# Where the causal mask of the attention scores is applied: mask matmuls on the score tiles, or GpSimd selects on the tiles of exponentials

### Which function is being tuned?

```python
def _L0_attn_ref(x, W_q, W_dkv, W_uk, W_uv, W_o, ln_gamma, ln_beta):
    q = (x @ W_q).reshape(b, t, 16, 16).transpose(0, 2, 1, 3)
    ...
    q = apply_rope(q)
    k = apply_rope(k)
    scores = jnp.einsum('bhqd,bhkd->bhqk', q, k) / jnp.sqrt(jnp.float32(HEAD_DIM))
    causal = jnp.tril(jnp.ones((t, t), dtype=bool))
    scores = jnp.where(causal[None, None], scores, -jnp.inf)
    attn = jax.nn.softmax(scores, axis=-1)
    out = jnp.einsum('bhqk,bhkd->bhqd', attn, v)
    ...

x = _layernorm(x + _L0_attn_ref(x, ...))          # causal, t = 4096
x = _layernorm(x + _L0_ffn_ref(x, ...))
x = _layernorm(x + _L1_attn_ref(x, ...))          # not causal
x = _layernorm(x + _L1_ffn_ref(x, ...))
```

### Which lines change?

The score tiles get no mask matmuls any more. Once the four exponentials of a diagonal key tile are there, GpSimd sets their 128 x 128 squares above the diagonal to zero in place, all four heads in one `affine_select` of 128 x 512 elements, and the value matmuls of these tiles wait for it. The mask of the row maxima stays as it was.

```diff
--- before.py
+++ after.py
@@ -656,6 +656,10 @@
     for u in range(UNITS):
         n_key.append(n_key[-1] + keys(u))
     per_key = n_key[-1]
+
+    def last_score(u, kt):
+        return place[u][plan[u].index(("score", kt, GH - 1))]
+
     NEG = GH * QT
     HV = HD + 1
 
@@ -681,7 +685,7 @@
         rden = sb("rden", [P, QT, GH])
         if causal:
             pick = sb("pick", [P, 2, P], BF16)
-            band = sb("band", [P, 2, 2, P], BF16)
+            band = sb("band", [P, 2, P], BF16)
 
         ones_set = core.sem(pre + "ones_set")
         k_got = core.pair(pre + "k_got")
@@ -698,6 +702,8 @@
         max_taken = core.sem(pre + "max_taken")
         neg_steps = core.sem(pre + "neg_steps")
         neg_set = core.sem(pre + "neg_set")
+        masked = core.sem(pre + "masked")
+        tile_here = core.sem(pre + "tile_here")
         NEG_STEPS = 3
 
         ring = lambda at: ps[:, (0, 1, 7)[at % 3], :]
@@ -715,10 +721,17 @@
 
                             pool.affine_select(out=pick[rows, m], in_=pick[rows, m], compare_op=ALU.not_equal, fill=1.0,
                                                base=m * HALF, pattern=[[-1, P]], channel_multiplier=1).then_inc(ones_set, 1)
-                            pool.affine_select(out=band[rows, m, 0], in_=band[rows, m, 0], compare_op=ALU.is_ge, fill=MASKED,
+                            pool.affine_select(out=band[rows, m], in_=band[rows, m], compare_op=ALU.is_ge, fill=MASKED,
                                                base=m * HALF, pattern=[[-1, P]], channel_multiplier=1).then_inc(ones_set, 1)
-                            pool.affine_select(out=band[rows, m, 1], in_=band[rows, m, 1], compare_op=ALU.is_ge, fill=MASKED,
-                                               base=-m * HALF, pattern=[[1, P]], channel_multiplier=-1).then_inc(ones_set, 1)
+                    pool.wait_ge(ones_set, 10)
+                    with pool.Fori(0, 2) as gp:
+                        for u in range(UNITS):
+                            for kt in range(keys(u) - QT, keys(u)):
+                                pool.wait_ge(emptied, gp * per_ring + last_score(u, kt) + 4)
+                                pool.sem_inc(tile_here, 1)
+                                square = probs[:, (n_key[u] + kt) % PBUFS, :, width(u, kt):width(u, kt) + P]
+                                pool.affine_select(out=square, in_=square, compare_op=ALU.is_ge, fill=0.0, base=0,
+                                                   pattern=[[0, GH], [1, P]], channel_multiplier=-1).then_inc(masked, 1)
 
             @block.sync
             def _(sp):
@@ -777,9 +790,9 @@
 
             @block.tensor
             def _(pe):
-                def add_band(dst, b, kind, m):
+                def add_band(dst, b, m):
                     rows = slice(b * HALF, (b + 1) * HALF)
-                    return pe.matmul(dst, pick[rows, m], band[rows, m, kind], start=False, stop=(m == 1))
+                    return pe.matmul(dst, pick[rows, m], band[rows, m], start=False, stop=(m == 1))
 
                 def take_max(i, u, at, pair):
                     j, qt, c = maxima(u)[i]
@@ -794,7 +807,7 @@
                     if diagonal:
                         for m in range(2):
                             for b in range(2):
-                                mm = add_band(bank(b)[:, qt * P:wide], b, 0, m)
+                                mm = add_band(bank(b)[:, qt * P:wide], b, m)
                     mm.then_inc(max_scored, 1)
 
                 def turn_max(count, at):
@@ -803,7 +816,7 @@
 
                 pe.sem_inc(values_done, PBUFS)
                 if causal:
-                    pe.wait_ge(ones_set, 14)
+                    pe.wait_ge(ones_set, 10)
                 pe.wait_ge(k_got[0], 96)
                 pe.wait_ge(q_got[slot_of(0)], 96)
                 for n, (w, i) in enumerate(before_loop):
@@ -828,14 +841,10 @@
                             if what == "score":
                                 _, kt, h = step
                                 b, j = half_of(h)
-                                diagonal = causal and kt >= nk - QT
                                 lo = width(u, kt)
                                 rows = slice(b * HALF, b * HALF + MROWS)
                                 mm = pe.matmul(ring(at)[:, lo:QB], K[rows, u // NQB, j, kt * P:(kt + 1) * P],
-                                               Q[rows, slot_of(u), j, lo:QB], start=True, stop=not diagonal)
-                                if diagonal:
-                                    for m in range(2):
-                                        mm = add_band(ring(at)[:, lo:lo + P], b, 1, m)
+                                               Q[rows, slot_of(u), j, lo:QB], start=True, stop=True)
                                 mm.then_inc(scored, 1)
                             elif what == "max":
                                 w, i = step[1:]
@@ -852,8 +861,10 @@
                             elif what == "values":
                                 v, kt, part = step[1:]
                                 if part == 0:
-                                    last = place[v][plan[v].index(("score", kt, GH - 1))]
-                                    pe.wait_ge(emptied, gp * per_ring + last + 4)
+                                    if causal and kt >= keys(v) - QT:
+                                        pe.wait_ge(masked, gp * (UNITS * QT) + v * QT + kt - (keys(v) - QT) + 1)
+                                    else:
+                                        pe.wait_ge(emptied, gp * per_ring + last_score(v, kt) + 4)
                                     if kt == 0:
                                         pe.wait_ge(out_kept, now + 1)
                                 lo = max(width(v, kt), part * (QB // 2))
```

### What did one profiled run look like?

The page is one execution under the profiler, slowest core; times in us unless marked ns, Lnnn a source line. Parts: engine busy times, 40 slices in busy tenths (PEclk is TensorE's granted clock), DMA queues, the critical chain, the costliest instruction groups (busy, mean ns, idle before and its releaser), DMA issues. The chain is left out here.

```text
span 5625.6 us, 124341 instructions
## 1 busy us (share of the span) xinstructions
PE 5083.1 (90%) x43370; PEld 2099.0 (37%) x43370; DVE 4706.6 (84%) x5375; ACT 3734.9 (66%) x7102; POOL 218.3 (4%) x278
## 2 busy tenths in 40 slices
PE   7589999999999588767999999999999999999686
PEld 4233434433434255432333333333333333333332
DVE  3578888789889689738999999999999999999635
ACT  2067787677777311123888888888888888888331
POOL 3100000000000000130000000000000000000201
PEclk8589999999999799986999999999999999999886
DMA  4421020020020100070200011000200002000000
GB/s 124 100 27 21 11 41 10 11 41 8 11 41 11 27 12 11 16 199 14 41 5 7 5 20 26 7 5 8 38 8 8 4 6 40 8 5 5 8 0 30
DMA packets 131642, 142.86 MB, mean 25 GB/s; under 512 B 64650, under 2 KB 99402, under 8 KB 129098
## 3 DMA queue, kind: packets, MB, share of 16 engines
q1 hardware_dynamic: 131050, 134.90, 11.7%
HBM read 86.84 MB, written 46.66 MB: 24 GB/s over the span
## 5 line engine op out<-in xcount | busy, mean ns | idle before, releaser
L917 DVE TENSOR_REDUCE att_mx<-ps 128x2 f32<-128x1024 f32 (+2 forms) x3335 | 3897.6, 1192 | 345.7 <-PE ps L792 269.1
L898 ACT ACTIVATE att_probs<-ps 128x512 f32<-128x512 f32 (+3 forms) x6400 | 3388.9, 583 | 699.8 <-PE ps L834 265.1
L861 PE MATMUL ps<-att_probs,att_V 128*17 128x256 f32 (+1 forms) x25088 | 1968.0, 388 | 19.5 <-issue 19.5
L834 PE MATMUL ps<-att_Q,K 50*128 50x512 f32 (+3 forms) x6400 | 1685.2, 494 | 48.3 <-ACT att_probs L898 24.9
L792 PE MATMUL ps<-K,att_Q 48*128 48x512 f32 x6670 | 1464.0, 420 | 143.8 <-DMA K<-khi_scratch 85.2
L834 PEld LDWEIGHTS ps<-att_Q,K 50*128 50x128 f32 x6400 | 652.4, 185 | 1403.2 <-ACT att_probs L898 1328.9
L861 PEld LDWEIGHTS ps<-att_probs,att_V 128*17 128x17 f32 x25088 | 427.0, 96 | 1084.5 <-issue 629.5
L792 PEld LDWEIGHTS ps<-K,att_Q 48*128 48x128 f32 x6670 | 671.6, 194 | 232.2 <-DVE att_mx L917 137.8
L878 ACT ACTIVATE att_negT<-ps 32x128 fp32r<-32x128 f32 x66 | 16.6, 252 | 235.4 <-PE ps L802 235.4
L1172 PE MATMUL ps<-wguT,mlp_xqT 128*128 128x512 f32 (+1 forms) x384 | 168.0, 589 | 0.5 <-DVE mlp_h L1275 0.2
L782 PE MATMUL ps<-att_band,att_pick 64*128 64x128 bf16 x2080 | 162.6, 224 | 0.0
(11 more groups left out here) (211 smaller groups left out, 2420.6 us busy)
## 6 DMA issues: line engine op xcount, KB each, us to landing
K<-khi_scratch SPq DMA_DIRECT2D x40, 512.0 KB, 17.3
att_Q<-qhi_scratch SPq DMA_DIRECT2D x272, 64.0 KB, 2.4
att_V<-v_scratch SPq DMA_DIRECT2D x10, 1088.0 KB, 33.5
K<-klo_scratch SPq DMA_DIRECT2D x20, 512.0 KB, 17.3
v_scratch<-proj_vpad SPq DMA_DIRECT2D x16, 544.0 KB, 3.9
att_Q<-qlo_scratch SPq DMA_DIRECT2D x136, 64.0 KB, 2.3
att_Q<-att_negT SPq DMA_DIRECT2D x264, 4.0 KB
proj_x<-in_L_attn_x SPq DMA_DIRECT2D x8, 512.0 KB, 5.2
```

Of the source, the lines that this page charges most:

```text
L834: mm = pe.matmul(ring(at)[:, lo:QB], K[rows, u // NQB, j, kt * P:(kt + 1) * P], Q[rows, slot_of(u), j, lo:QB], start=True, stop=not diagonal)
L861: mm = pe.matmul(ps[VW * h:VW * h + HV, 6, lo:(part + 1) * (QB // 2)], V[:, v // NQB, kt, HV * h:HV * (h + 1)], probs[:, (n_key[v] + kt) % ...
L898: act.activation(probs[:, (n_key[u] + kt) % PBUFS, column(h), lo:QB], ring(at)[:, lo:QB], ACT.Exp, scale=SCALE).then_inc(emptied, 1)
L917: dve.tensor_reduce(mx[:, min(u % NQB, 1), :, j, qt, c], ps[:, 2 + 2 * pair:4 + 2 * pair, 0:max_width(u, i) // 2], AX.X, ALU.max).then_inc ...
```

### What were the times without the change?

| | |
|---|---|
| median of 3 runs | 5643.69 us (5638.26 to 5659.79) |
| profiled execution | 5627.52 us, span 5625.6 us |
| TensorE matmul busy | 5083.1 us (90%) |
| VectorE busy | 4706.6 us (84%) |
| ScalarE busy | 3734.9 us (66%) |
| GpSimd busy | 218.3 us (4%) |
| mask matmuls (L782), both kinds | x2080, 162.6 us, 224 ns each |
| row-maximum reduces (L917) | x3335, 3897.6 us |
| exponentials (L898) | x6400, 3388.9 us |

### What did the forecast say?

The prediction took TensorE to bound the causal attention: at most 46 us of mask matmuls saved, less a quarter for VectorE's reduces, with selects hidden, made 35 us gained and 5608 us, range 5592 to 5636.

### Did it help?

The kernel needs nearly the same time, 0.36% less.

| | before | after |
|---|---|---|
| median of 20 runs | 5643.34 us | 5619.79 us (5582.74 to 5646.32) |
| profiled execution, span | 5625.6 us | 5614.8 us |
| mean granted clock, profiled execution | 0.929 | 0.922 |
| mask matmuls | x2080 | x1056 |
| selects on exponentials | none | x128, 635 ns each |

The ratio of the times is 0.9964, with a 95% interval of 0.9946 to 0.9982: 20 us faster (10 to 30), where 35 were forecast. The two medians lie 24 us apart. Slow runs, one of the 20 before (7337.66 us) and, further down, one of the 12 of the kernel with neither masks nor selects (5692.29 us, clock 0.907), are left out of all ratios, mean clocks and lines, but are counted in the medians.

What follows compares the result with a forecast made beforehand.

Steps and rivals of the forecast that it cites:

- TensorE bounds the causal attention: Causal attention: TensorE is the limit; dropping score masks saves 0.18 us for each of 256 diagonal pairs, 46 us at most.
- A quarter is taken off: Beside the diagonal pairs: VectorE's gapless reduces, 1.24 us for each pair, hold TensorE, so only 35 us are gained.
- GpSimd's selects take at most 1.2 us and are covered: Diagonal key tiles: 128 selects of at most 1.2 us, hidden because values come about 3.7 us after the last score.
- The sum, 35 us: Whole kernel: at most 46 us of removed mask matmuls, less a quarter for VectorE, gives 35 us gained, 5608 us.
- The outcome that the forecast held most likely: Whole kernel: faster by over 0.5%, given a chance of 0.64; within 0.5% had 0.28.
- The rival, selects of 4 us that hold TensorE, near 5790 us: Diagonal key tiles: each of 128 selects holds TensorE about 1.5 us, 190 us of waits against 46 saved; slower had 0.08.

### Why 20 us and not 35: the gain was all there, and the clock took back more than half

The main cause of the outcome: at an equal granted clock the kernel after is 45 us faster, but its mean granted clock fell from 0.9263 to 0.9211 (23 runs of the kernel before, 12 of the kernel after, on one chip), and at about 48 us for each 0.01 that gives back 25 us. 45 - 25 = 20. What makes the clock fall is open.

- **TensorE bounds the causal attention, and each pair of diagonal scores (two scores of a key tile on the diagonal, 256 pairs in all) loses 0.18 us of mask matmuls, 46 us in all.** Right, and to the size. The pair went from 0.85 to 0.66 us. A unit is 512 queries by 4 heads. At the full clock the time from the end of one unit to the end of the next fell by 1.2 to 1.8 us, mean 1.46, in the units of 8 to 24 key tiles, which is 0.18 us for each of its 8 pairs; taken for all 32 units that is 47 us. Read from straight lines of time over mean clock, at a clock of 0.925, the kernels are 46 us apart in runs on one chip, and 44 us in a set of runs not all on one chip.
- **A quarter is taken off because VectorE's reduces run without a gap beside the diagonal pairs.** Wrong. The forecast read one stretch of nine reduces and made a limit of it. In that stretch the reduces did follow each other without a gap, and after the change sixteen of them did, for 18.3 us; but behind them VectorE waited for TensorE again, 0.3 to 0.6 us at a time. From 700 us to the end of the stage before the change it had idled 148 us, most of it waiting for TensorE. TensorE's own waits for the reduces were 11.3 us in the whole stage before and 12.9 us after. That the two pairs of maximum banks let TensorE run ahead for that long is argued from the program. The intervals from unit to unit shortened by the full 1.46 us.
- **GpSimd's selects take at most 1.2 us and are covered.** Right. They took 0.635 us. With the masks kept and the selects added, a unit took what it had taken without them (52.52 and 52.51 us) and the kernel lay 2 us higher at equal clock; with the masks gone and no selects it lay at 5602 us at a clock of 0.925, with them at 5601. In the trace of the kernel after, TensorE's weight loads waited 2.1 us for selects in all.
- **The sum, 35 us.** It missed the term of the clock. The forecast priced TensorE's work at the clock of the rows, which was the full one, and took this clock as given. In the profiled executions 0.97 was granted from 330 to 1860 us before the change and 0.95 after it; the time at the half level in that stage, estimated from the granted clock, was 78 us before, and 143 and 156 us in two executions after. The removal of the matmuls is enough for a lower clock: with the masks gone and no selects the mean clock was 0.9223 against 0.9271. It isn't shown that less work for TensorE is the reason, as with all masks kept and only the selects added the clock was lower too, 0.9237. The outcome that the forecast held most likely, more than 0.5% (28 us) faster, isn't what the ratio of 0.9964 says, though its interval, 0.18 to 0.54%, just reaches it. That the deduction for VectorE went the same way as the unforeseen one is luck: 46 less 11 for the wrong reason, where 25 was due for another.
- **The rival, selects of 4 us that hold TensorE, near 5790 us.** Not borne out; it needed six times the length measured.

How the clock gave it back can be read in the trace. Around the first unit of four key tiles, where all scores are diagonal and so the loss of mask matmuls is densest, in the profiled execution of the kernel after TensorE waited 0.66 us for the negated maxima, and right after it 16 value matmuls took 1.91 us instead of 1.06: the stretch ran at 0.54 of the clock where it had run at 1.00, and took 14.8 us instead of 11.3. The lower mean clock, 0.0052, is by an estimate 0.0104 x 5620 = 58 us more at the half level, as a microsecond there lowers the mean by half of its share. The lines of time over clock price the fall at 25 us. The Trainium skill, TensorE: Matmul & The Clock Gate, section "HAM oscillation — how this bites in real kernels", counts the loss as half of the time spent at the half rate, an estimate of 29 us by its rule; the runs about agree.

What lets the clock fall was not settled. When TensorE's 0.66 us of waiting were filled with twelve matmuls that nobody needs, this unit's 16 value matmuls took 1.06 us again, but the clock fell 6 us later, and in the other three units of four key tiles they still took 1.55 to 1.91 us; the kernel was not measurably faster. A second execution of the kernel after had the wait of 0.66 us in the first unit and took 1.06 us behind it, and before the change a wait of 0.84 us for a DMA in the same stretch left the clock at 1.00. With the masks gone and no selects, waits of only 0.25 to 0.41 us stood ahead of slowed value matmuls in all four units. So the falls gather around these units when the masks are gone, but no single wait there explains them. Nor is it settled why the kernels with masks and selects together show a clock 0.002 to 0.003 below before's; doubling the selects did not lower it further.

### What carries over to other kernels?

Where TensorE is the limit and its granted clock isn't 1.00 all through, matmuls taken away can be worth their time at the full clock less what the clock takes back; here that was 25 of 45 us. Plot the time of the runs against their mean clock before judging a change of less than 1%: two lines 46 us apart were clear with 12 and 23 runs, while the ratio of the times said 20 us with an interval from 10 to 30. The gap between the lines says what the work was worth, the ratio what the kernel gained; a change has to be judged by both. And one stretch of an engine without gaps isn't a limit: take the interval from the end of a unit to the end of the next for all units, which here repeated within 0.2 us and gave the gain of a change to a tenth of a microsecond.

### What did the runs show that was not expected?

- The scatter of one kernel's times goes with its granted clock: over 20 runs of the kernel after, from 0.915 to 0.929, the time ran from 5646 down to 5583 us, with a correlation of 0.96.
- The mask matmuls of a pair of scores cost 0.18 us, and the same number again behind them 0.36 us. Why the first are cheaper was not tried.
- An affine select of 128 x 512 elements in four strided squares took 635 ns, one of 128 x 128 took 290 ns: four times the elements for 2.2 times the time.
- Adding selects to a kernel that kept all its masks lowered its mean clock from 0.9271 to 0.9237, though TensorE waited for none of them.
- 128 selects beside the reduces left these at a mean of 1133 ns in the causal attention, against 1134 ns before. The Trainium skill, SBUF — State Buffer, states in the section "Who interferes with whom" that on trn2 VectorE's `tensor_reduce` never contends with GpSimd for the shared port; the trace agrees.
